# Four 96-wide heads packed into three 128-wide blocks in the first cross-attention of a two-layer Perceiver

**Trace summary.** How to read it: one execution, slowest core, us unless ns; L and a number is a source line. 1 busy time by engine, 2 the same in 40 slices (tenths; PEclk the granted TensorE clock), 3 DMA queues, 4 the chain that set the end, 5 groups by cost and what they waited for, 6 DMA issues and landing times.

```text
span 3024.1 us, 67981 instructions
## 1 busy us (share of the span) xinstructions
PE 2652.0 (88%) x26905; PEld 1906.2 (63%) x27058; DVE 1611.8 (53%) x2880; ACT 1487.2 (49%) x3654; POOL 1532.9 (51%) x1468
## 2 busy tenths in 40 slices
PE   4999999988878879998999999999999999666664
PEld 3777877777655556665776677667767677344441
DVE  3554444455677775764334433443343444468877
ACT  3655555555444443334554555554554555333335
POOL 4655555555555554564444444444444455345553
PEclk9999999999989999999999999999999999877877
DMA  6764544566545652334343434343434454334332
GB/s 197 155 140 109 125 113 114 127 144 134 128 88 113 128 115 75 100 87 89 85 112 76 112 85 113 79 117 80 117 88 107 91 132 97 82 75 85 59 65 70
DMA packets 628811, 318.26 MB, mean 105 GB/s; under 512 B 537348, under 2 KB 545412, under 8 KB 628488
## 3 DMA queue, kind: packets, MB, share of 16 engines
q1 hardware_dynamic: 628488, 313.82, 45.1%
HBM read 158.54 MB, written 25.17 MB: 61 GB/s over the span
## 4 chain that ended last, share of the span: by engine, by line
PE 65%; DVE 15%; ACT 6%; POOL 5%; issue 5%; DMA 4%; SPq 1%; ACTq 0%; DVEq 0%
PE bank L1491 58%; PE bank L1567 6%; DMA arena<-arena 3%; DVE arena L1343 2%; DVE arena L1338 2%; DVE arena L381 1%; POOL arena L937 1%; DVE arena L1348 1%; DVE arena L1321 1%; DVE arena L1331 1%; ACT arena L367 1%; POOL arena L977 1%; ACT arena L1041 1%; ACT arena L1053 1%; POOL arena L969 1%
## 5 line engine op out<-in xcount | busy, mean ns | idle before, releaser
L1491 PE MATMUL bank<-arena 128*128 128x512 bf16 (+6 forms) x9272 | 1274.4, 294 | 56.8 <-DVE arena L381 30.3
L1491 PEld LDWEIGHTS bank<-arena 128*128 128x128 bf16 (+2 forms) x9408 | 757.6, 100 | 518.1 <-issue 70.4
L1491 PE MATMUL bank<-xg,arena 128*128 128x256 bf16 (+1 forms) x7584 | 923.9, 281 | 75.7 <-DMA xg<-xn_scratch 36.2
L1491 PEld LDWEIGHTS bank<-xg,arena 128*128 128x128 bf16 (+1 forms) x7584 | 784.2, 107 | 177.2 <-issue 58.1
L942 POOL TENSOR_TENSOR arena<-arena 128x384 f32<-128x384 f32 (+1 forms) x256 | 307.7, 1202 | 514.5 <-DVE arena L1266 514.4
L937 POOL TENSOR_TENSOR arena<-arena 128x512 bf16<-128x512 f32 x256 | 304.8, 1192 | 423.4 <-ACT arena L1041 423.4
L1056 ACT ACTIVATE arena<-bank 128x512 bf16<-128x512 f32 (+3 forms) x384 | 211.5, 551 | 548.7 <-PE bank L1491 548.0
L1258 DVE TENSOR_TENSOR arena<-bank,arena 128x512 bf16<-128x512 f32 (+2 forms) x256 | 171.8, 671 | 396.3 <-ACT arena L1056 396.3
L1064 ACT ACTIVATE arena<-bank,arena 128x192 f32<-128x192 f32 x768 | 312.6, 419 | 76.0 <-DVE arena L1262 73.9
L1567 PE MATMUL bank<-arena 128*96 128x256 bf16 (+1 forms) x1280 | 256.8, 332 | 42.0 <-DMA arena<-arena 29.7
L1276 DVE TENSOR_TENSOR X<-bank,X 128x512 f32<-128x512 f32 x128 | 88.4, 691 | 340.6 <-PE bank L1491 340.6
(11 more groups left out here) (132 smaller groups left out, 2676.2 us busy)
## 6 DMA issues: line engine op xcount, KB each, us to landing
arena<-in_ctxT SPq DMA_DIRECT2D x256, 256.0 KB, 3.6
xg<-xn_scratch SPq DMA_DIRECT2D x176, 256.0 KB, 3.6
xn_scratch<-arena SPq DMA_DIRECT2D x80, 256.0 KB, 2.9
wstage<-in_L_xattn_Wq SPq DMA_DIRECT2D x8, 1024.0 KB
wstage<-in_L_xattn_Wo SPq DMA_DIRECT2D x8, 1024.0 KB
arena<-arena SPq DMA_TRANSPOSE x320, 3.7
X<-in_x SPq DMA_DIRECT2D x4, 1024.0 KB, 10.8
out_x<-X SPq DMA_DIRECT2D x16, 256.0 KB, 2.0
```

The source lines that it names most:

```text
L1491: mm = pe.matmul(ps, stat(s), mov(m), start=first and n == 0, stop=last and n == 2, skip_group_check=True)
```

**Starting point.**

- median of 3 runs: 3020.86 us (3015.56 to 3023.48)
- the profiled execution: 3025.86 us, span 3024.1 us
- granted TensorE clock, mean: 0.942
- busy: PE, PEld, DVE, ACT, POOL: 2652.0 (88%), 1906.2, 1611.8, 1487.2, 1532.9 us
- chain that ended last, by engine: PE 65%, DVE 15%, ACT 6%, POOL 5%, issue 5%, DMA 4%
- DMA packets: 628811, 318.26 MB

**Computes.**

```python
def _L0_xattn_ref(latents, context, Wq, Wk, Wv, Wo):
    H, KV, HD = (16, 4, 96)
    G = H // KV
    hidden = jnp.concatenate([context, latents], axis=1)
    q = (latents @ Wq.T).reshape(b, q_len, H, HD)
    k = (hidden @ Wk.T).reshape(b, s_len, KV, HD)
    v = (hidden @ Wv.T).reshape(b, s_len, KV, HD)
    ...
    scores = jnp.einsum('bkgqd,bksd->bkgqs', q, k) * scale
    attn = jax.nn.softmax(scores.astype(jnp.float32), axis=-1).astype(q.dtype)
    out = jnp.einsum('bkgqs,bksd->bkgqd', attn, v)
    return out.transpose(...).reshape(b, q_len, H * HD) @ Wo.T

x = x + _L0_xattn_ref(_layernorm(x, axis=-1), ctx_4096, L0_xattn_Wq, ...)
```

**Modification.** A query block now holds one head's 96 rows and 32 rows (a third) of the fourth head, so three blocks of 128 replace four of 96 in the query projection; three DMAs inside SBUF move the thirds to a tile position of their own before the scores, and the scores wait for them. The values' product is cut into matmuls of 32 output rows, which write head 0, 1, 2 to rows 0 to 95 and a third of the fourth head to rows 96 to 127 of the three column blocks. The output weights are loaded in the same packing (two DMAs), and the output product has three blocks of 128 contraction rows. Splitting the query weights takes two instructions in place of one, per part.

```diff
+        self.packed = hd == 96
+        self.outs = 3 if self.packed else self.nh
...
+        def packings(c, part, n):
+            d, stage = chunk_dst(c, part, n)
+            if isinstance(c, Cross) and c.packed and c.chunks[n][0] == "wq":
+                d = d.rearrange("p k (i m) -> p k i m", i=3)
+                own = stage[:, :, 0:3 * c.hd].rearrange("p k (i m) -> p k i m", i=3)
+                fourth = stage[:, :, 3 * c.hd:4 * c.hd].rearrange("p k (i m) -> p k i m", i=3)
+                return [(d[:, :, :, 0:c.hd], own), (d[:, :, :, c.hd:P], fourth)]
+            return [(d, stage)]
...
+                if u == 0 and c.packed:
+                    put("fourth", 0, 1)
                 put("top", u + 2)
                 put("scores", u + 3)
...
+                    sp.dma_start(stage[0:c.hd], heads[0:3 * c.hd].rearrange("(i p) m -> p i m", i=3)).then_inc(w_in[n % 2], 16)
+                    sp.dma_start(stage[c.hd:P], heads[3 * c.hd:4 * c.hd].rearrange("(i p) m -> p i m", i=3)).then_inc(sm["wo4_in"], 16)
...
+                    elif what == "fourth":
+                        sp.wait_ge(sm["proj_free"], 2 + t0["proj_full"] + U * c.nf + 2)
+                        q = xb[c].q[:, par, :, :].rearrange("p s (b h t) -> p (s b) h t", b=GB, h=c.nh)
+                        for i in range(3):
+                            sp.dma_start(q[32 * i:32 * i + 32, :, 3, :], q[c.hd:P, :, i, :]).then_inc(q4_in[par], 16)
...
-                        dst = xb[c].att[0:c.hd, n // 2, HI, :].rearrange("p (h t) -> p h t", h=c.nh)[:, :, 64 * (n % 2):64 * (n % 2) + 64]
-                        act.activation(dst, pv_ps[0:c.hd, 0:c.nh * L].rearrange("p (h t) -> p h t", h=c.nh), ACT.Copy).then_inc(sm["pv_hi"], 1)
+                        dst = xb[c].att[:, n // 2, HI, :].rearrange("p (h t) -> p h t", h=c.outs)[:, :, 64 * (n % 2):64 * (n % 2) + 64]
+                        act.activation(dst, pv_ps[:, 0:c.outs * L].rearrange("p (h t) -> p h t", h=c.outs), ACT.Copy).then_inc(sm["pv_hi"], 1)
...
+                first, third, fourth = (0, slice(0, 2 * L)), (1, slice(0, L)), (1, slice(L, 2 * L))
+                moved = [(slice(v * L, (v + 1) * L), fourth, 3, v, i) for v in range(3) for i in range(5)]
+                packed_pv = []
+                for i in range(5):
+                    packed_pv += [(slice(0, 2 * L), first, r, r, i) for r in range(3)] + moved[2 * i:2 * i + 2]
+                for i in range(5):
+                    packed_pv += [(slice(2 * L, 3 * L), third, r, r, i) for r in range(3)] + moved[10 + i:11 + i]
...
+                        if kind == "q" and c.packed:
+                            for j in range(1 if m else 2):
+                                i = 2 * m + j
+                                for k in range(KC):
+                                    mm = product(ps[:, j * GB * L:(j + 1) * GB * L], lambda s: w(wq, s, k, i * P, (i + 1) * P),
+                                                 lambda s: xg[:, par, :, s, k, :], k == 0, k == KC - 1)
...
+                            if c.packed:
+                                pe.wait_ge(q4_in[par], (U - par) * 24 + 48)
...
+                        if c.packed:
+                            for cols, mov, r, v, i in packed_pv:
+                                stat, chunk = terms[i]
+                                mm = pe.matmul(pv_ps[32 * r:32 * r + 32, cols], stat[:, 32 * v:32 * v + 32], turned[:, mov[0], chunk, mov[1]],
+                                               start=i == 0, stop=i == 4, skip_group_check=True)
+                            mm.then_inc(sm["pv_full"], 1)
+                            return
...
-                        for q_ in range(c.nh):
-                            mm = product(out_ps[:, :], lambda s: att[0:hd, n, s, q_ * P:(q_ + 1) * P],
-                                         lambda s: wo[0:hd, s, q_ * D:(q_ + 1) * D], q_ == 0, q_ == c.nh - 1)
+                        for q_ in range(c.outs):
+                            mm = product(out_ps[:, :], lambda s: att[:, n, s, q_ * P:(q_ + 1) * P],
+                                         lambda s: wo[:, s, q_ * D:(q_ + 1) * D], q_ == 0, q_ == c.outs - 1)
```

More of the change, by code:

```diff
@@ L55, in __init__ @@
         else:
-            self.chunks = [("wq", 0, KC), ("wk", 0, KC), ("wv", 0, KC), ("wo", 0, self.nh)]
+            self.chunks = [("wq", 0, KC), ("wk", 0, KC), ("wv", 0, KC), ("wo", 0, self.outs)]
         self.nw = len(self.chunks)
@@ L209, in build @@
                 w.wk, w.wv = cv([2, KC * c.hd], BF16), cv([2, KC * c.hd], BF16, 20992)
-                w.wo = cv([2, c.nh * D], BF16)
+                w.wo = cv([2, c.outs * D], BF16)
                 w.q = cv([2, 2, GB * c.nh * L], BF16)
@@ L214, in build @@
                 w.probs = cv([2, c.pairs, KEYS], F32)
-                w.att = cv([GT, 2, c.nh * P], BF16)
+                w.att = cv([GT, 2, c.outs * P], BF16)
                 w.xpb = cv([2, c.pairs, 2 * KEYS], BF16)
@@ L293, in build @@
                  "ctx_ok proj_full proj_hi proj_free s_full nmax nbias_ok exp_ok rinv_ok p_ok t_full t_hi "
-                 "t_free pv_full pv_hi pv_free o_full o_free bias_in shifted summed top_ok plo_ok wo_in bq_in bk_in pt_go xg_go lo_go bias_lo bz_ok "
+                 "t_free pv_full pv_hi pv_free o_full o_free bias_in shifted summed top_ok plo_ok wo_in wo4_in bq_in bk_in pt_go xg_go lo_go bias_lo bz_ok "
                  "rope_ok rope_lo zero_ok rot_ok h_hi h_ok gate_ok sh_ok y_stat y_mv y_var y_rstd y_n y_g y_b "
@@ L300, in build @@
         xg_in = [sem("xg_in0"), sem("xg_in1")]
+        q4_in = [sem("q4_in0"), sem("q4_in1")]
         pt_in = [sem("pt_in0"), sem("pt_in1")]
@@ L309, in build @@
         START = 1
-        once = ("ln_stat ln_mv ln_rstd ln_xn xr_hi xr_lo f1_ok wo_in bq_in bk_in pt_go xg_go lo_go bias_lo bz_ok ident_set ident_ok const_ok x_out bias_in wt_in gb_in wsum wsum_ps wm wt_ok nmr_ok ms_ok rms_ok z_ok am_ok sc_ok "
+        once = ("ln_stat ln_mv ln_rstd ln_xn xr_hi xr_lo f1_ok wo_in wo4_in bq_in bk_in pt_go xg_go lo_go bias_lo bz_ok ident_set ident_ok const_ok x_out bias_in wt_in gb_in wsum wsum_ps wm wt_ok nmr_ok ms_ok rms_ok z_ok am_ok sc_ok "
                 "qs_ok q_ok xq_ok q_turn q_evac y_full yb_ok gelu_ok xz_ok xo_ok rnd_ok").split()
@@ L348, in wchunk @@
                 return d[:, i:i + n, :], P, hd
-            d = w.wo[0:hd, part, :].rearrange("p (h m) -> p h m", h=c.nh)
-            return d[:, i:i + n, :], hd, D
+            rows = P if c.packed else hd
+            d = w.wo[0:rows, part, :].rearrange("p (h m) -> p h m", h=c.outs)
+            return d[:, i:i + n, :], rows, D
+        def packings(c, part, n):
[6 more added lines that the diff above has]
+            return [(d, stage)]
         def chunk_dst(c, part, n):
@@ L365, in w_split_hi @@
                 act.wait_ge(sm[c.chunks[n][0] + "_in"], 32)
-            d, stage = chunk_dst(c, HI, n)
-            act.activation(d, stage, ACT.Copy).then_inc(sm["w_hi"], 1)
+            if isinstance(c, Cross) and c.packed and c.chunks[n][0] == "wo":
+                act.wait_ge(sm["wo4_in"], 16 * (h + 1))
+            for d, stage in packings(c, HI, n):
+                e = act.activation(d, stage, ACT.Copy)
+            e.then_inc(sm["w_hi"], 1)
         def w_split_lo(dve, c, n, h):
@@ L380, in w_split_lo @@
                 return
-            dve.tensor_tensor(lo, stage, hi, ALU.subtract).then_inc(sm["w_free"], 1)
+            for (hi, stage), (lo, _) in zip(packings(c, HI, n), packings(c, LO, n)):
+                e = dve.tensor_tensor(lo, stage, hi, ALU.subtract)
+            e.then_inc(sm["w_free"], 1)
         def stage_of(slot, rows, n, m):
@@ L418, in fill_io, with packed_io @@
             return views
+        def packed_io(c, m, par, part):
+            n = 1 if m else 2
+            ps = proj_ps[m % 2][:, 0:n * GB * L].rearrange("p (h b t) -> p h b t", h=n, b=GB)
+            q = xb[c].q[:, par, part, :].rearrange("p (b h t) -> p b h t", b=GB, h=c.nh)
+            return ps, q[:, :, 2 * m:2 * m + n, :].rearrange("p b h t -> p h b t")
         def latent_io(c, ps, par, part, b, j):
@@ L524, in opening @@
             first += [rows("r3", 2, 0), rows("r3", 3, 0), rows("r4", 2, 0), rows("r4", 3, 0)] + each(X0, "xin", 1, [0]) + each(X0, "cin", 1) + each(X0, "cin", 2)
-            first += each(X0, "fill", 0, range(2, X0.nf)) + [rows(k, t, 0) for k, _ in ROWS for t in (4, 5)] + each(X0, "ctx", 1)
+            first += each(X0, "fourth", 0, [0]) + each(X0, "fill", 0, range(2, X0.nf)) + [rows(k, t, 0) for k, _ in ROWS for t in (4, 5)] + each(X0, "ctx", 1)
             slots = [first] + cross_rest(X0) + cross_head(X0, 0, False)
@@ L760, in chunk_in @@
                 _, stage = chunk_dst(c, HI, n)
+                if isinstance(c, Cross) and c.packed and name == "wo":
+                    heads = a[nm + "_Wo"].rearrange("(v r) m -> v r m", v=KV)[bass.ds(h, 1), :, :].rearrange("o r m -> (o r) m")
```

(18 more changed lines are left out.)

**Outcome.** Slower: a run takes 0.59% more time than it did.

The packed kernel took 3036.05 us (median; 3032.84 to 3041.95) against 3019.23 for the kernel before: ratio 1.0059, 95% interval 1.0043 to 1.0075. It is 17 us slower, while its TensorE has less to do. In the traces X0 itself ends at 821.2 us instead of 814.9, 6 us later.

The account below looks back on a forecast made before the run. The prediction took TensorE to be the limit where the change acts: 3021 us, less 88 of matmuls removed, plus 6 for the narrower values' product and 6 of new waits, gives 2945 us, range 2905 to 2985.

Parts of the forecast that it names:

- TensorE bounds the first cross-attention: Where the change acts, between 150 and 450 us, TensorE is the limit, 96 to 97% busy at granted clock 0.99.
- Work removed: 88 us, less 6 for the narrower values' product: Query and output matmuls save 2.84 us a group, 88 over 31 groups; values' product at 0.77 us a batch loses 6.
- the feared 3117 us of a serial values' product: Strongest way to a slower kernel: narrow matmuls don't overlap, 2.16 us a batch, adding 184 us; slower given 0.07 overall.
- The three DMAs are issued one slot before the scores and should hide: The fourth head's DMAs, issued one slot (over 5 us) before the scores needing them, should hide; no term in the sum.
- The second pass over the split weights stays off the path: The second pass over split weights, like the smaller evictions, stays off the path; no term in the sum.
- 6 us of new waits: Shorter slots leave less slack for softmax and the transposes; 6 us of new waits allowed.
- The opening, left out of the sum: The first group lies in the opening, where loads bound it; the saving was counted over the other 31 groups.

**Why the prediction was wrong.**

The main cause: the scores of each group waited for the three small DMAs that put the fourth head's queries in place, because those DMAs stood in the in-order SyncE queue behind a transpose that waits for a softmax, and behind loads. With only the wait moved three slots later TensorE's idle time before the scores, 47 us in this stage, was gone and the kernel fell from 3036.05 to 2996.03 us, and with the DMAs left out as well to 2976.19, against 3019 before (both kernels leave out the fourth head's scores).

- *TensorE bounds the first cross-attention.* Right for the kernel before (96 to 97% busy). It does not say that a kernel with less TensorE work is still bound by it: the packed one was busy 86 to 89%.
- *Work removed: 88 us, less 6 for the narrower values' product.* Nearly right. TensorE's busy time in the stage fell by 76 us (731 to 655; 72 with the matmuls that the traces lack). The mis-sized term is small and on the good side: 45 matmuls of 32 output rows took 0.62 us a batch, not 0.77; five wide ones had taken 0.71. To the start of the next matmul both took about 0.55 us. They overlap across row blocks, so the feared 3117 us of a serial values' product is excluded. Waiting took some of the gain back in TensorE's clock: behind a wait of 7.59 us six score matmuls took 1.12 us, at a granted clock of 0.50 (1.2 GHz), where they took 0.66 at 1.00 (2.4 GHz).
- *The three DMAs are issued one slot before the scores and should hide.* This step, which put them at nothing in the sum, failed. The slot counted was TensorE's, but SyncE works through its queue in order, and stood at a transpose until POOL had split the probabilities of an earlier batch. In one group that split ended at 408.57 us, the transpose and three loads were issued, the three DMAs were started between 411.65 and 413.00, and the last landed at 418.47, 5.5 us later (1.9 at the shortest), with 768 KB of loads issued just ahead; TensorE had stood idle for 1.70 us before the scores. The transpose ahead of the next group's DMAs waits for a softmax whose scores follow these, so the delay can be handed from group to group; that loop is read from the trace, not isolated by a run. Issued one slot earlier, ahead of that transpose, the same DMAs delayed no scores in the steady groups and the kernel took 3003.92 us. The Trainium skill, "DMA: Bandwidth & Descriptors", section "Anatomy of one DMA — SWDGE (gpsimd) path", says that a semaphore wait happens on the issuing sequencer before dispatch. That section is on DMAs that GpSimd issues; the trace agrees for SyncE, which issued the waiting transpose 0.15 us after that split had ended and the DMAs behind it later. The Trainium skill, "DMA: Bandwidth & Descriptors", section "Queues, rings and completion order", says that each DMA engine takes descriptors in ring order. No run here shows that by itself; 1.9 us at the shortest to 9.7 us from issue to landing would fit it.
- *The second pass over the split weights stays off the path.* Right: TensorE waited for these splits 8.4 us before and 8.2 after.
- *6 us of new waits.* This failed too: TensorE's idle time in the stage grew by 82 us, 84 to 166. About 40 us of the whole outcome is the wait for the DMAs (3036 to 2996). About 20 is their presence with nobody waiting soon (2996 to 2976), seen as 21 us more of waiting for transposes. The last part, 32 us more idle than before with no such DMA at all, is put down to the shorter slots, from one group followed in the trace: from the scores of a group's first batch to its values' product TensorE used to have 12.25 us of other work, and with the packing 10.7, less than softmax and transpose took (11.1). Over 500 us without the DMAs TensorE waited for transposes 24 times (19.6 us), before 6 times (7.9 us). With only values' product and output packed the kernel took 3010.09 us, with 26 us more idle than before.
- *The opening, left out of the sum.* It lost 5.5 us (first eviction at 73.3 us, before at 67.8): the first group's DMAs were issued behind eight loads of context. TensorE stood idle for 13.47 us before that group's scores. With the wait moved three slots later it was back at 67.5.

Adding up by the traces alone: TensorE's idle time in the stage was 166 us in the packed kernel, 133 with the wait moved three slots later, 116 without the DMAs and 84 before, so 33, 18 and 32 us of waiting stand against 76 us of work saved, and the stage ends 6 us later. The whole kernel took 17 us more by its medians. Of the other 11 us, 7 are there because the profiled execution of the kernel before lay that far above its median, and 4 arose behind the stage. The parts also depend on the order in which they were taken away. Open: whether the 20 us are the 1.9 us a group that SyncE spends on issuing or the 26,000 more packets under 512 bytes; and why nearly half of the 32 us (14) falls in the last quarter of the stage, where the next stage's loads share the queue.

**What to carry to other kernels.**

A small DMA put between two steps of a pipelined loop can cost more by its place in the queue than by its bytes: here 32 us came back when only the place of issue changed. List what stands ahead of it there, what each of those waits for, and whether that in turn depends on the step being fed. When work is cut from the engine that bounds a loop, compare the other chain's latency with the work that used to cover it; where the cover was only just long enough, part of the cut comes back as waiting.

**What the runs showed of the hardware.**

- The narrow matmuls were cheap: 15 of 128 columns and 30 of 64 took 0.55 to 0.62 us together, 12 to 14 ns each with their weight loads, with pairs that write the same row block back to back. One alone lasted 194 to 222 ns on average, so they overlapped. The Trainium skill, "TensorEngine Tiling (Array Packing)", section "Key Properties", says that different tiles load weights and multiply in parallel; the trace agrees.
- A copy of 32 KB inside SBUF took SyncE 0.61 us to issue (median of 96), no less than a context load of 256 KB (0.57 us, median of 89 between 150 and 650 us).
